# W1's parts in W1's order, W2's parts kept in DRAM, biases loaded per block, and the high part of x on VectorE

### What is the reference?

```python
logits = xf @ Wg                                   # 4096 tokens, 8 experts
top_vals, top_idx = jax.lax.top_k(logits, 2)
top_w = softmax(top_vals)
h = relu(einsum('td,edf->tef', xf, W1) + b1)       # W1: 8 x 128 x 512
sparse = einsum('te,tef,efd->td', combine, h, W2)  # W2: 8 x 512 x 128
sparse = sparse + combine @ b2
shared = relu(xf @ Ws1 + bs1) @ Ws2 + bs2
out = sparse + shared
...
x = x + 0.5 * ffn(layernorm(x))
x = x + attention(layernorm(x))
x = x + 0.5 * ffn(layernorm(x))
```

### Which lines change?

- W1's high and low part are kept in W1's own order (column p of chunk c at p * 4 + c). VectorE's cast and subtraction then read and write in order, and the weight loads of the hidden matmuls read every fourth float.
- W2 is split once per launch: in shared blocks 4 to 7 of the first layer ScalarE makes the high and VectorE the low part of two experts each, and SyncE stores both to DRAM. An expert block then loads its two parts (512 KB) in place of W2 (256 KB), and neither VectorE nor GpSimd splits W2 in the expert stages.
- b1 and b2 of a block's expert come by small transfers of their own for each block, in place of one load of all at the start.
- The high part of a block's x is copied on VectorE, just ahead of its low part, and no more on ScalarE.
- Some semaphores are merged.

```diff
+    w2_kept = nc.dram_tensor("w2_parts", (E, P, 2 * F), F32, kind="Internal").ap()
...
-        b1_col = sb("b1_col", [P, E * FC]); b2_col = sb("b2_col", [P, E])
+        b1_now = sb("b1_now", [P, 2, FC]); b2_now = sb("b2_now", [P, 2])
...
-        w1_hi = sb("w1_hi", [P, 2, FC, P], F32R); w1_lo = sb("w1_lo", [P, 2, FC, P], F32R)
-        w2_hi = sb("w2_hi", [P, 2, FC, P], F32R); w2_lo = sb("w2_lo", [P, 2, FC, P], F32R)
+
+        w1_hi = sb("w1_hi", [P, 2, P, FC], F32R); w1_lo = sb("w1_lo", [P, 2, P, FC], F32R)
+
+        w2_parts = sb("w2_parts", [P, 2, 2, FC, P], F32R)
...
+        w2_whole = (w1_raw[:, 0], w2_raw[:, 0])
...
+        def w2_split_at(k):
+
+            return (2 * k - E, 2 * k - E + 1) if E <= 2 * k < 2 * E else ()
...
-                    wh, wl, xh, xl = w1_hi[:, par, c, :], w1_lo[:, par, c, :], xb_hi[:, par, :], xb_lo[:, par, :]
+                    wh, wl, xh, xl = w1_hi[:, par, :, c], w1_lo[:, par, :, c], xb_hi[:, par, :], xb_lo[:, par, :]
...
-                    wh, wl = w2_hi[:, par, c, :], w2_lo[:, par, c, :]
+                    wh, wl = w2_parts[:, par, 0, c, :], w2_parts[:, par, 1, c, :]
                     if c == 0:
-                        pe.wait_ge(s["w2_lo"], k + 1)
+                        pe.wait_ge(s["w2_in"][par], 32 * (half + 1))
...
+                if place == 2:
+                    for e in w2_split_at(k):
+                        act.wait_ge(const_in, 16 * (LOADS + e + 1))
+                        act.wait_ge(pads_in, 32 + 16 * (e - 1)) if e > 1 else None
+                        act.activation(w2_parts[:, e % 2, 0, :, :].rearrange("p c d -> p (c d)"), w2_whole[e % 2], ACT.Copy)\
+                           .then_inc(w2_high, 1)
...
-            def x_hi(k, par):
-                act.wait_ge(s["x_ps"], k + 1)
-                wait(act, s["h_ps"], FC * (k - 1))
-                act.activation(xb_hi[:, par, :], bank[:, T_BANK, :], ACT.Copy).then_inc(s["x_hi"], 1)
...
+            def relu(k, par, c):
+                bias = b1_now[:, par, c:c + 1] if routed else bs1_col[:, c:c + 1]
+                if routed and c == 0:
+                    act.wait_ge(s["b1_in"], 16 * (k + 1))
...
+                bias = b2_now[:, par:par + 1] if routed else bs2_col[:, 0:1]
@@ dve_route, beside
+                if place == 2:
+                    for e in w2_split_at(k):
+                        dve.wait_ge(w2_high, e + 1)
+                        dve.tensor_tensor(w2_parts[:, e % 2, 1, :, :].rearrange("p c d -> p (c d)"), w2_whole[e % 2],
+                                          w2_parts[:, e % 2, 0, :, :].rearrange("p c d -> p (c d)").bitcast(F32),
+                                          ALU.subtract).then_inc(w2_low, 1)
@@ dve_blocks
-                dve.tensor_copy(w1_hi[:, par, :, :], w1_raw[:, par, :].rearrange("d (p c) -> d c p", c=FC))\
+                dve.tensor_copy(w1_hi[:, par, :, :].rearrange("d p c -> d (p c)"), w1_raw[:, par, :])\
...
-                dve.tensor_tensor(w1_lo[:, par, :, :], w1_raw[:, par, :].rearrange("d (p c) -> d c p", c=FC),
-                                  w1_hi[:, par, :, :].bitcast(F32), ALU.subtract).then_inc(s["w1_lo"], 1)
-
-            def w2(k, par, half):
-                dve.wait_ge(s["loaded"][par], 48 * (half + 1))
-                wait(dve, s["h_used"], FC * (k - 1))
-                dve.tensor_copy(w2_hi[:, par, :, :].rearrange("p c d -> p (c d)"), w2_raw[:, par, :])\
-                   .then_inc(s["w2_hi"], 1)
+                dve.tensor_tensor(w1_lo[:, par, :, :].rearrange("d p c -> d (p c)"), w1_raw[:, par, :],
+                                  w1_hi[:, par, :, :].rearrange("d p c -> d (p c)").bitcast(F32), ALU.subtract)\
+                   .then_inc(s["w1_lo"], 1)
 
             def x_lo(k, par):
+                dve.wait_ge(s["x_ps"], k + 1)
+                wait(dve, s["h_ps"], FC * (k - 1))
+                dve.tensor_copy(xb_hi[:, par, :], bank[:, T_BANK, :]).then_inc(s["x_hi"], 1)
                 dve.wait_ge(s["x_hi"], k + 1)
                 dve.tensor_tensor(xb_lo[:, par, :], bank[:, T_BANK, :], xb_hi[:, par, :].bitcast(F32), ALU.subtract)\
@@ pool_blocks
-            def w2(k, par):
-                pool.wait_ge(s["w2_hi"], k + 1)
-                pool.tensor_tensor(w2_lo[:, par, :, :].rearrange("p c d -> p (c d)"), w2_raw[:, par, :],
-                                   w2_hi[:, par, :, :].rearrange("p c d -> p (c d)").bitcast(F32), ALU.subtract)\
-                    .then_inc(s["w2_lo"], 1)
@@ sp_blocks
-                sp.dma_start(w2_raw[:, par, :], W2[bass.ds(e, 1), :, :].rearrange("o (p c) d -> (o p) (c d)", c=FC))\
-                  .then_inc(s["loaded"][par], 16)
+
+            def load_w2(k, par):
+                at_k = slice(k, k + 1) if isinstance(k, int) else bass.ds(k, 1)
+                e = sp.value_load(blk_e[0:1, at_k], min_val=0, max_val=E - 1)
+                wait(sp, s["h_used"], FC * (k - 1))
+                wait(sp, s["yT"], k - 1)
+                alone(sp)
+                sp.dma_start(w2_parts[:, par, :, :, :].rearrange("p h c d -> p (h c d)").bitcast(F32),
+                             w2_kept[bass.ds(e, 1), :, :].rearrange("o p f -> (o p) f")).then_inc(s["w2_in"][par], 16)
+                sp.dma_start(b2_now[:, par:par + 1], b2[bass.ds(e, 1), :].rearrange("o (p c) -> (o p) c", c=1))\
+                  .then_inc(s["w2_in"][par], 16)
+
+            def load_b1(k, par):
+                at_k = slice(k, k + 1) if isinstance(k, int) else bass.ds(k, 1)
+                e = sp.value_load(blk_e[0:1, at_k], min_val=0, max_val=E - 1)
+                wait(sp, s["b1_in"], 16 * k)
+                alone(sp)
+                wait(sp, s["relu"], FC * (k - 1))
+                alone(sp)
+                sp.dma_start(b1_now[:, par, :], b1[bass.ds(e, 1), :].rearrange("o (p c) -> (o p) c", c=FC))\
+                  .then_inc(s["b1_in"], 16)
 
             def body(k, par, half):
-                load(k, par, half)
+                if exists(k, count):
+                    load(k, par, half)
+                if exists(k - 1, count):
+                    load_w2(k - 1, 1 - par)
+                if exists(k, count):
+                    load_b1(k, par)
                 if s is ex[0] and isinstance(k, int) and k == 1:
@@ the block of sync
-                     (b1_col[:, :].rearrange("p (e c) -> p e c", c=FC), b1.rearrange("e (p c) -> p e c", c=FC)),
-                     (b2_col[:, :], b2.rearrange("e d -> d e")),
...
+            sp.wait_ge(const_in, 16 * LOADS)
+            for e in range(E + 1):
+                if e < E:
+                    wait(sp, w2_low, e - 1)
+                    wait(sp, w2_high, e)
+                    sp.dma_start(w2_whole[e % 2], W2[e].rearrange("(p c) d -> p (c d)", c=FC)).then_inc(const_in, 16)
+                if e > 0:
+                    sp.wait_ge(w2_low, e)
+                    sp.wait_ge(pads_in, 32 + 16 * (e - 1))
+                    sp.dma_start(w2_kept[e - 1], w2_parts[:, (e - 1) % 2, :, :, :].rearrange("p h c d -> p (h c d)").bitcast(F32))\
+                      .then_inc(pads_in, 16)
```

More of the change, by code:

```diff
@@ L170, in macaron @@
         xr = y_rows
-        xrT_hi, xrT_lo = (w1_hi[:, p, :, :].rearrange("p c n -> p (c n)") for p in range(2))
+        xrT_hi, xrT_lo = (w1_hi[:, p, :, :].rearrange("p n c -> p (n c)") for p in range(2))
         picked = sb("picked", [P, 2, QT, 2, D])
@@ L196, in macaron @@
         const_in = sem("const_in"); aside = sem("aside"); x_first = sem("x_first"); x_loaded = sem("x_loaded")
-        wg_in = sem("wg_in"); wg_parts = sem("wg_parts")
+        wg_parts = sem("wg_parts")
         pool_const = sem("pool_const"); dve_const = sem("dve_const"); pads_in = sem("pads_in")
@@ L212, in macaron @@
                 if kind == "expert":
-                    s |= sems(f"{kind}{f}", "result w1_hi w1_lo w2_hi w2_lo x_ps x_hi x_lo")
-                    s["loaded"] = sem2(f"loaded_{kind}{f}")
+                    s |= sems(f"{kind}{f}", "result w1_hi w1_lo x_ps x_hi x_lo b1_in")
+                    s["loaded"] = sem2(f"loaded_{kind}{f}"); s["w2_in"] = sem2(f"w2_in_{kind}{f}")
                     s["stored"] = sem2(f"stored_{kind}{f}")
                 group.append(s)
-        at = sems("att", "init biased stats mv var rstd xn nmax_parts s_ps s_read st_ps probs pv_ps ctx_raw rden "
+        at = sems("att", "biased stats mv var rstd xn nmax_parts s_ps s_read st_ps probs pv_ps ctx_raw rden "
                          "nmaxT_ps nmaxT turn_ps turned ctxT_ps ctxT o_ps added v_ps v xT_ps xT q_ps q k_ps k "
@@ L221, in macaron @@
         nmax_in = sem2("nmax_in")
-        qk_out = sem("qk_out"); stack_const = sem("stack_const"); stack_zero = sem("stack_zero")
+        w2_high = sem("w2_high"); w2_low = sem("w2_low")
+        qk_out = sem("qk_out"); stack_const = sem("stack_const")
         stack_in = sem2("stack_in")
@@ L310, in turn_x @@
             def turn_x(k, par, half):
-                pe.wait_ge(s["loaded"][par], 48 * (half + 1))
```

(63 more changed lines are left out.)

4 lines of the change are left out of this document (removed).

### What does the profiler show before the change?

One profiled execution on the slowest core, in us unless ns is written; L12 is line 12 of the kernel. 1 busy time (PEld: TensorE's weight loads), 2 busy tenths in 40 slices (PEclk: granted clock), 3 DMA queues, 4 the chain that ended last, 5 costly groups with the idle time before them and its releaser, 6 DMA issues. The chain is left out here.

```text
span 1082.6 us, 19282 instructions
## 1 busy us (share of the span) xinstructions
PE 942.7 (87%) x4864; PEld 615.9 (57%) x4864; DVE 854.5 (79%) x2150; ACT 696.5 (64%) x1232; POOL 459.8 (42%) x457
## 2 busy tenths in 40 slices
PE   3798489999627999999998999999996789999995
PEld 2576377777403455455554545555543567777674
DVE  6787479999528878888887889898953589999868
ACT  0466378888410776667676576766673478888784
POOL 4777238888721102011413204130304528888830
PEclk9999789999855999999999899999997789999998
DMA  6113745455214213130414014131100434455335
GB/s 184 48 48 129 236 120 158 155 158 156 72 59 139 77 35 115 36 113 21 134 36 129 25 35 133 35 98 35 56 3 23 146 117 156 156 156 156 101 103 157
DMA packets 88998, 109.54 MB, mean 101 GB/s; under 512 B 14617, under 2 KB 52633, under 8 KB 88921
## 3 DMA queue, kind: packets, MB, share of 16 engines
q1 hardware_dynamic: 78936, 88.09, 27.1%
q0 software_dynamic: 9984, 20.60, 5.8%
HBM read 62.41 MB, written 41.45 MB: 96 GB/s over the span
## 5 line engine op out<-in xcount | busy, mean ns | idle before, releaser
L1110 DVE TENSOR_REDUCE sb_nmax<-banks 128x1 f32<-128x512 f32 x512 | 331.2, 680 | 40.1 <-PE banks L949 33.9
L1048 ACT ACTIVATE sb_probs<-banks 128x512 f32<-128x512 f32 x320 | 179.4, 604 | 122.4 <-PE banks L958 119.1
L958 PE MATMUL banks<-sb_xb,sb_xT 128*128 128x512 f32 x512 | 228.8, 452 | 1.3 <-ACT sb_probs L1048 0.8
L949 PE MATMUL banks<-sb_xT,sb_xb 128*128 128x512 f32 x512 | 212.5, 423 | 18.9 <-DVE sb_nmax L1110 11.4
L807 POOL DMA_INDIRECT expert_rows<-sb_y_rows,sb_result_i x184 | 196.2, 1066 | 50.5 <-issue 49.7
L718 DVE TENSOR_TENSOR sb_h_lo<-banks,sb_h_hi 128x512 fp32r<-128x512 f32 x248 | 165.4, 685 | 42.3 <-ACT sb_h_hi L421 41.9
L958 PEld LDWEIGHTS banks<-sb_xb,sb_xT 128*128 128x128 f32 x512 | 96.1, 189 | 127.4 <-ACT sb_probs L1048 74.1
L421 ACT ACTIVATE sb_h_hi<-banks 128x512 fp32r<-128x512 f32 x248 | 148.8, 600 | 13.6 <-PE banks L308 1.7
L415 ACT ACTIVATE banks<-banks,sb_b_col 128x512 f32<-128x512 f32 x184 | 122.3, 665 | 26.9 <-PE banks L308 16.0
L949 PEld LDWEIGHTS banks<-sb_xT,sb_xb 128*128 128x128 f32 x512 | 99.4, 195 | 56.3 <-DVE sb_nmax L1110 36.6
L784 POOL DMA_INDIRECT sorted_rows<-sb_y_rows,sb_row_i x64 | 62.4, 976 | 94.1 <-DVE sb_row_i L553 76.9
(11 more groups left out here) (178 smaller groups left out, 1721.4 us busy)
## 6 DMA issues: line engine op xcount, KB each, us to landing
sb_w_raw<-in_L_ffn_W_dram SPq DMA_DIRECT2D x92, 256.0 KB
sb_x_rows<-sorted_rows SPq DMA_DIRECT2D x46, 260.0 KB
sb_picked<-expert_rows SPq DMA_DIRECT2D x16, 512.0 KB, 4.4
sb_xb<-q_stacks SPq DMA_DIRECT2D x32, 192.0 KB
sb_xT<-k_stacks SPq DMA_DIRECT2D x128, 48.0 KB
sorted_rows<-sb_no_tokens SPq DMA_DIRECT2D x16, 260.0 KB, 2.7
sb_xT<-sb_probs SPq DMA_DIRECT2D x4, 1024.0 KB, 10.4
q_stacks<-sb_qk_hi SPq DMA_DIRECT2D x14, 256.0 KB
```

What stands on the lines that cost most here:

```text
L949: pe.matmul(bank[:, S_BANK + third(par, j), :], q_st[:, g, qt * P:(qt + 1) * P], k_st[:, g, r, :], start=True, stop=True).then_inc(at["s_p ...
L958: pe.matmul(bank[:, ST_BANK + third(par, s), :], k_st[:, g, r, kt * P:(kt + 1) * P], q_st[:, g, :], start=True, stop=True).then_inc(at["st ...
L1048: act.activation(ring(s), bank[:, ST_BANK + third(par, s), :], ACT.Exp).then_inc(at["probs"], 1)
L1110: dve.tensor_reduce(nmax[:, g % 2, r:r + 1, qt], bank[:, S_BANK + third(par, j):S_BANK + third(par, j) + 1, :], AX.X, ALU.max, negate=True ...
```

### How fast was the old version?

| what | value |
|---|---|
| median of 3 runs | 1086.92 us (1085.7 to 1088.05) |
| the profiled execution | 1084.42 us, span 1082.6 us |
| TensorE busy, share of the span | 942.7 us, 87% |
| VectorE busy, share | 854.5 us, 79% |
| ScalarE busy, share | 696.5 us, 64% |
| GpSimd busy, share | 459.8 us, 42% |
| first expert stage, first load issued to the last transposes | 116.56 us to 289.25 us |
| fills of the sorted rows in DRAM, eight transfers | issued from 95.76 us on, 8.45 us |
| low part of h, VectorE, mean | 685 ns |
| high part of x, ScalarE, mean | 600 ns |
| low part of W2, GpSimd, mean | 1303 ns |
| idle time of TensorE's loads before the transposes of x at 206.09 us | 0.30 us, ended by the transfers |

### What happened to the run time?

Slower: a run takes 1.8% more time than it did.

| | before | after |
|---|---|---|
| median | 1086.56 us (1085.7 to 1088.05, 4 runs) | 1106.83 us (1102.81 to 1108.59, 4 runs) |
| profiled execution, span | 1084.42 us, 1082.6 us | 1102.81 us, 1101.0 us |
| fills of the sorted rows issued from | 95.76 us | 116.73 us |
| first load of an expert block issued | 116.56 us | 128.78 us |
| last transposes of x, first expert stage | 273.62 us | 289.15 us |

The ratio is 1.018 with a 95% interval of 1.015 to 1.021: the change made the kernel 20 us slower. In the two traces the difference of the spans is 18.4 us. Of it 12.2 us are there at the first load of the first expert stage, 15.0 us at its end (303.39 to 318.38), 13.5 us at the fills of the second layer, and the second expert stage adds the rest, 4.9 us. So most is lost once, ahead of the first expert block, and a little in each of the 46 blocks.

What follows compares the result with a forecast made beforehand. The prediction took TensorE, with VectorE almost equally full, to bound the expert stages. It summed 1086.9 - 10 (TensorE's waiting given back) + 3 (late first loads, more bytes) = 1080 us, range 1066 to 1102 us.

Steps and rivals of the forecast that it cites:

- TensorE and VectorE bound the expert blocks: Two expert stages: of 40 us TensorE is busy 39.35 us and VectorE 37.95 us, almost equally full.
- relief of VectorE gives back waits of TensorE: Expert blocks: about 0.8 us a block off VectorE; TensorE waits about 0.5 us a block and gets half back.
- the 0.25 us that were forecast: Expert blocks: half of TensorE's waiting regained per block, over 40 steady blocks 10 us.
- VectorE's new durations: Expert blocks: W1's two operations at 417 and about 690 ns, the high part of x about 690 ns.
- the fills of the sorted rows would slip the first load by 1 to 3 us: Before the first expert block: fills follow the last W2 split, mostly hidden behind GpSimd's scatters; first loads slip 1 to 3 us.
- the last split, at about 107 us: Shared blocks: the last W2 split ends at about 107 us, and the fills (8.45 us of issue) come after it.
- a weight load in steps of 16 bytes stays hidden: TensorE's 12 hidden matmuls a block: a load of 90 ns, even doubled, stays under the 0.23 us spacing.
- The prediction's own way to a slower kernel: Hidden matmuls: 0.30 us loads would add 0.84 us a block, 39 us in all, about 1120 us; chance of slower 0.30.
- 256 KB more a block cost 1 us in all: Expert blocks: x already arrived 0.30 us late for its transposes; the extra bytes return 1 us or so as waits.
- 10 us of gain against 3 us of cost: Whole kernel: TensorE's regained waiting less the costs, 1086.9 - 10 + 3 = 1080 us.

### Why was the prediction wrong?

Forecast were 1080 us, 7 us less than before; measured were 1106.83 us, 20 us more. The main cause of the measured outcome is the one-time split of W2's eight matrices inside the shared blocks of the first layer. With the split left out, and each W2 only copied from DRAM to DRAM, the changed kernel took 1090.96 us in place of 1106.83 us: 15.9 us less by the medians, 11.9 us less between the two profiled runs. The prediction had put it at 1 to 3 us.

- **That TensorE and VectorE bound the expert blocks, and that relief of VectorE gives back waits of TensorE: right.** In the kernel before a block's first hidden product waited for VectorE's subtraction on W1. The gap ahead of a block's first hidden product fell from 0.48 to 0.24 us, and the one behind it from 0.33 to 0.23 us, 0.34 us a block in all, more than the 0.25 us that were forecast. VectorE's new durations came as forecast, 419 and 682 ns for W1's parts and 687 ns for the high part of x.
- **That the fills of the sorted rows would slip the first load by 1 to 3 us: the term that was mis-sized most.** The first load slipped by 12.2 us, from 116.56 to 128.78 us. The step that failed was to take the last split, at about 107 us, for the moment at which SyncE is free; it was free for the fills at 116.73 us, though the counts that they need were there at 97.64 us. The low part of the last but one W2 was ready at 111.7 us, each store waits for the store ahead of it (3.60 us of the chain), and the last was issued at 115.33 us. The fills went out from 116.73 to 125.6 us and took another 2.12 us to land. Before, they had been issued by 104.2 us; with the same 2.12 us they had landed by 106.3 us, and SyncE was ready to load some 9 us before the scatters let it (first load at 116.56 us, its register reads ahead of it). A slip of 21 us against 9 us of slack is the 12 us. Placing the split in shared blocks 0 to 3 doesn't free it: the kernel took 1101.87 us, since VectorE then had the router's counts ready 12.3 us later than in the kernel before.
- **That a weight load in steps of 16 bytes stays hidden: wrong.** The prediction took a load for 90 ns, because four transposes pass in 0.36 us, and a doubled one, 180 ns, for harmless beside matmuls 0.23 us apart. But loads overlap, so that spacing isn't a load's duration: those of the hidden matmuls already took 194 to 196 ns before the change, and took 309 to 320 ns after it, longer than the spacing. Even so, in a run of matmuls a load is nearly hidden (0.235 us apart, from 0.23), as the next one starts 0.23 us after it and before it has ended. It shows where the run restarts behind transposes: the second matmul then starts 0.43 us after the first, from 0.31 us, twice a block. With loads of neighbouring floats a block that didn't wait for x took 6.40 us in place of 6.74 us, so the step costs 0.34 us in such a block, as much as VectorE's relief had won; in the kernel's time it was 7.3 us. The prediction's own way to a slower kernel named this load and set its mark at 0.30 us, which was passed. It expected each of 12 loads to add what it lasts beyond the spacing, 39 us in all, and that did not happen. That its 1120 us lie nearer to the measured time than 1080 us is luck, as most of the loss came from the split. The Trainium skill, "SBUF — State Buffer", in its part on the port swizzle, says that SBUF is read in lines of 16 bytes and that at least two accesses to a line are needed to hide the latency of the memory. The trace agrees for the one step that is tried here: a step of 16 bytes took TensorE's loads from about 190 to about 310 ns, and VectorE's W1 subtraction from 682 to 1067 ns.
- **That 256 KB more a block cost 1 us in all, as x comes later: mis-sized, and put on the bytes.** The prediction took an idle time of 0.30 us before the transposes for a late x; in the kernel before they waited for W1, x and W2 together, and the profile names a weight's transfer. After the change every second block waited for x, and the mean gap ahead of its transposes grew from 0.26 to 0.37 us. SyncE reads the expert's number from SBUF for W2 and again for b1, and issues five transfers a block in place of three, all in one order; the load of the next x stands behind them, and those behind the release of W2's buffer. With one of these reads taken out, and as many bytes moved, the blocks took 6.68 us on the mean, from 6.86 us, and the kernel 1099.69 us. With the split, the steps and this read all taken out, the kernel took 1072.71 us and moved 204 GB/s in the blocks, against 190 GB/s after the change, so the 256 KB more did not set the time of the changed kernel. Every second block still waited for x there, 3.3 us in 12 blocks, and whether the order of SyncE or the bytes are behind that rest stays open.
- **The sum.** Forecast were 10 us of gain against 3 us of cost. The gain was there: 13.6 us remain against the kernel before once the three costs are out (1086.33 to 1072.71 us). By the traces some 3 us of it come from GpSimd's earlier scatters, which the prediction didn't have. The three costs came to 34.1 us together.

### What carries over to other kernels?

Work that is "done once" needs a place where no in-order queue holds something else behind it: look at what stands next in the issuing engine's own program, and how much slack it has, here 9 us against a slip of 21. When a read in steps moves from one engine to another, look at the places where the new engine's pipeline restarts, not at its steady pace. And when transfers become more and smaller, count the issuing engine's register reads and issues per block against the period: here one read less was worth 7 us.

### What did the runs show that I had not expected?

- The loads of TensorE's weights overlap: with 0.31 us each they start 0.23 us apart. A longer weight load so barely moves the pace of matmuls that follow each other (0.229 to 0.235 us), but sets the gap at a restart almost in full: 0.12 us of gap for 0.12 us of load.
- Two small costs weren't additive: taken out alone, the steps gave 7.3 us and the register read 7.1 us; together, on top of the kernel without the split, 18.3 us. In the traces a steady block of the first expert stage got shorter by 0.09 us with the first edit, by 0.18 us with the second, and by 0.46 us with both on top of the kernel without the split (means of 14 blocks).
- Two loads of all biases (2 transfers, the one of b2 of single floats) ahead of a transfer that GpSimd's scatters wait for held the whole router chain up by some 3 us: without them the scatters start at 21.73 us, from 24.78 us. This is read from the traces; no run changes it alone.
- VectorE's cast of W1 in steps took 0.63 us while GpSimd was idle and up to 1.44 us beside it, where its subtraction in the same steps took 1.04 to 1.09 us either way.
